# One over the q and k norms through DRAM and broadcast loads instead of TensorE broadcasts, attention three slots later

## What was changed

The rows of one over the norms leave in two goes. The first four q chunks and k are finished behind slot 17 (root at slot 17, reciprocal at slot 18), the other four behind slot 23. For each go SyncE stores the 128 x 512 rows to DRAM, waits for that store, and loads rows back with broadcast over 64 partitions: q's into `rbuf`, k's into `ptbuf` and `pbuf[1]`, in eight loads and then four. VectorE multiplies k at slot 26, q at slots 27 and 30, from SBUF. The ten broadcast products are gone, and so is `selT`; the factor 1/8 that it held is in `sel` and in the root's bias. Attention runs from slot 32 instead of 29. The next tile's mean runs at slot 52 instead of 55, between pairs 6 and 7: ScalarE copies the mean to SBUF, and the scores of pair 7 wait until the variance has left PSUM.

```diff
+            def store_norms(t, a):
+                SY.wait_ge(v_rrows, 2 * t + a + 1)
+                SY.dma_start(out=rr_dram[a].rearrange("g r t -> (g r) t"), in_=rows).then_inc(d_rr, 16)
+                SY.wait_ge(d_rr, 32 * t + 16 * a + 16)
+
+            def load_k_norms(t):
+                if t > 0:
+                    SY.wait_ge(t_pv, NPAIR * t)
+                for c in range(2):
+                    for par in range(2):
+                        SY.dma_start(out=KNORM[c][64 * par:64 * par + 64, :],
+                                     in_=rr_dram[0][c, 4 + par, :].unsqueeze(0).broadcast_to([64, TILE])
+                                     ).then_inc(d_kn, 16)
+
+            def load_q_norms(t, a):
+                for par in range(2):
+                    for hi in range(2):
+                        c = 2 * a + 4 * hi
+                        SY.dma_start(out=R3[64 * par:64 * par + 64, c:c + 2, :],
+                                     in_=rr_dram[a][2 * hi:2 * hi + 2, 2 * a + par, :].unsqueeze(0).broadcast_to(
+                                         [64, 2, TILE])).then_inc(d_qn[a], 16)
...
                     if 9 + g < SLOTS * NT and 9 + g != 7:
                         load(9 + g)
+                    if k == 19:
+                        store_norms(t, 0)
+                        load_q_norms(t, 0)
+                        load_k_norms(t)
+                    if k == 25:
+                        store_norms(t, 1)
+                        load_q_norms(t, 1)
...
             def qk(t, p):
                 if p == 0:
                     T.wait_ge(v_app, 10 * t + 10)
+                elif p == 7 and t + 1 < NT:
+                    T.wait_ge(v_var, t + 3)
...
-                    if k == 25:
-                        T.wait_ge(v_rrows, t + 1)
-                        T.wait_ge(s_v, t + 1)
-                        rms_bcast(0, 2, psX[:, 0:512])
-                        rms_bcast(1, 2, psX[:, 512:1024])
-                        rms_bcast(2, 0, psY[:, 0:512])
-                        rms_bcast(3, 0, psZ[:, 512:1024]).then_inc(t_rb, 1)
-                    if k == 26:
...
-                    if k == 27:
...
-                    if 29 <= k <= 50 and (k - 29) % 3 == 0:
-                        qk(t, (k - 29) // 3)
                     if 32 <= k <= 53 and (k - 32) % 3 == 0:
-                        transposes(t, (k - 32) // 3)
...
+                        qk(t, (k - 32) // 3)
+                    if 35 <= k <= 56 and (k - 35) % 3 == 0:
+                        transposes(t, (k - 35) // 3)
+                    if 36 <= k <= 57 and (k - 36) % 3 == 0:
+                        pv(t, (k - 36) // 3)
+                    if k == 52 and t + 1 < NT:
+                        T.wait_ge(v_sub, NPAIR * t + 7)
                         ln_stat(t + 1)
...
-                    if k == 24:
-                        V.wait_ge(s_rrows, t + 1)
+                    if k in (18, 24):
+                        V.wait_ge(s_rrows, 2 * t + (1 if k == 18 else 2))
                         V.reciprocal(rows, rows).then_inc(v_rrows, 1)
...
+                    if k in (27, 30):
+                        a = (27, 30).index(k)
+                        V.wait_ge(d_qn[a], 64 * (t + 1))
+                        for c in ((0, 1, 4, 5), (2, 3, 6, 7))[a]:
+                            V.scalar_tensor_tensor(Q3[:, c, :], Q3[:, c, :], qnw[:, 0:1], R3[:, c, :],
+                                                   op0=ALU.mult, op1=ALU.mult).then_inc(v_app, 1)
...
             def ln_m2(t):
                 S.wait_ge(t_stat, t + 2)
-                S.activation(stat, psX[:, 0:512], AF.Square).then_inc(s_m2, 1)
+                S.copy(XK3[:, 2, :], psX[:, 0:512])
+                S.activation(XK3[:, 1, :], psX[:, 0:512], AF.Square).then_inc(s_m2, 1)
```

More of the change, by code:

```diff
@@ L75, in _consts @@
     sel = np.zeros((128, 3 * 32), dtype=np.float32)
-    selT = np.zeros((128, 3 * 128), dtype=np.float32)
     blk = np.zeros((128, 128), dtype=np.float32)
@@ L80, in _consts @@
         for a in range(3):
-            sel[p, 32 * a + 2 * a + par] = 1.0 / 64.0
-            for g in range(4):
-                selT[32 * g + 2 * a + par, 128 * a + p] = 1.0 if a == 2 else 0.125
+            sel[p, 32 * a + 2 * a + par] = 1.0 / 64.0 if a == 2 else 1.0
         blk[p, 64 * par: 64 * par + 64] = 1.0 / 64.0
-    c["sel"], c["selT"], c["blk"] = sel, selT, blk
+    c["sel"], c["blk"] = sel, blk
     return c
@@ L95, in build_program @@
     w_sum = nc.dram_tensor("w_sum", [NB * 4 * 128, 1024], F32, kind="Internal").ap()
+    rr_dram = [nc.dram_tensor("rr%d" % i, [4, 32, TILE], F32, kind="Internal").ap() for i in range(2)]
     c_ident = inp("c_ident", [128, 128])
@@ L99, in build_program @@
     c_sel = inp("c_sel", [128, 96])
-    c_selT = inp("c_selT", [128, 384])
     c_blk = inp("c_blk", [128, 128])
@@ L105, in build_program @@
     c_muk = inp("c_muk", [128, NCH])
-    c_scal = inp("c_scal", [128, 2])
+    c_scal = inp("c_scal", [128, 3])
     sb = lambda name, shape: nc.alloc_sbuf_tensor(name, shape, F32).ap()
@@ L132, in build_program @@
     sel = sb("sel", [128, 96])
-    selT = sb("selT", [128, 384])
     blk = sb("blk", [128, 128])
@@ L139, in build_program @@
     muk = sb("muk", [128, NCH])
-    scal = sb("scal", [128, 2])
+    scal = sb("scal", [128, 3])
     xhbuf = sb("xhbuf", [128, NCH * HALO])
@@ L153, in build_program @@
     EPS_RM = scal[:, 1:2]
+    EPS_ROWS = scal[:, 2:3]
     chunks = lambda b, w: b.rearrange("p (c t) -> p c t", t=w)
@@ L174, in build_program @@
     SRC = {"xn": XN, "xk": XK3, "xr": XR3, "ka": KA, "o": Q3}
-    BCAST = [psX[:, 0:512], psX[:, 512:1024], psY[:, 0:512], psZ[:, 512:1024]]
+    KNORM = [ptbuf, pbuf[1]]
     stat = pbuf[0][:, 0:512]
@@ L210, in build_program @@
         t_seg, t_stat, t_halo, t_kvh, t_khms = sem("t_seg"), sem("t_stat"), sem("t_halo"), sem("t_kvh"), sem("t_khms")
-        t_vtr, t_krms, t_qrms, t_rb = sem("t_vtr"), sem("t_krms"), sem("t_qrms"), sem("t_rb")
+        t_vtr, t_krms, t_qrms = sem("t_vtr"), sem("t_krms"), sem("t_qrms")
+        d_rr, d_kn = sem("d_rr"), sem("d_kn")
+        d_qn = [sem("d_qn0"), sem("d_qn1")]
         t_qk, t_tr, t_pv = sem("t_qk"), sem("t_tr"), sem("t_pv")
@@ L282, in sync_program @@
             load(5)
-            for dst, src in [(muk, c_muk), (mur, c_mur), (ident, c_ident), (sel, c_sel), (selT, c_selT),
+            for dst, src in [(muk, c_muk), (mur, c_mur), (ident, c_ident), (sel, c_sel),
                              (blk, c_blk), (qnw, c_qnw), (knw, c_knw)]:
@@ L442, in rms_rows @@
                                 start=first, stop=last, tile_position=(0, 32 * group), skip_group_check=True)
[L444 to L447, removed]
             def kv_halo(m):
@@ L485, in tensor_program @@
                     if t == 0 and k == 3:
-                        T.wait_ge(d_const, 16 * 8)
+                        T.wait_ge(d_const, 16 * 7)
                         T.wait_ge(s_khsq, 1)
@@ L512, in tensor_program @@
                         for group, ci in enumerate((0, 1, 4, 5)):
-                            rms_rows(ci, 0, group, group >= 2, False)
+                            mm = rms_rows(ci, 0, group, group >= 2, True)
+                        mm.then_inc(t_qrms, 1)
                     if k == 23:
                         T.wait_ge(s_qsq, 4 * t + 4)
+                        T.wait_ge(s_rrows, 2 * t + 1)
                         for group, ci in enumerate((2, 3, 6, 7)):
-                            mm = rms_rows(ci, 1, group, False, True)
+                            mm = rms_rows(ci, 1, group, True, True)
@@ L532, in tensor_program @@
-                    if k == 27:
-                        T.wait_ge(v_app, 10 * t + 8)
-                        rms_bcast(0, 1, psX[:, 0:512])
-                        rms_bcast(1, 1, psX[:, 512:1024]).then_inc(t_rb, 1)
-                    if 29 <= k <= 50 and (k - 29) % 3 == 0:
-                        qk(t, (k - 29) // 3)
-                    if 32 <= k <= 53 and (k - 32) % 3 == 0:
-                        transposes(t, (k - 32) // 3)
-                    if 33 <= k <= 54 and (k - 33) % 3 == 0:
-                        pv(t, (k - 33) // 3)
@@ L542, in tensor_program @@
-                    if k == 55 and t + 1 < NT:
-                        T.wait_ge(v_sub, NPAIR * (t + 1))
+                    if 32 <= k <= 53 and (k - 32) % 3 == 0:
+                        qk(t, (k - 32) // 3)
[5 more added lines that the diff above has]
+                        T.wait_ge(v_sub, NPAIR * t + 7)
@@ L585, in ln_var @@
                 V.wait_ge(s_m2, t + 2)
-                V.tensor_tensor(stat, psX[:, 512:1024], stat, op=ALU.subtract).then_inc(v_var, 1)
+                V.tensor_tensor(XK3[:, 1, :], psX[:, 512:1024], XK3[:, 1, :], op=ALU.subtract).then_inc(v_var, 1)
             def ln_rstd(t):
                 V.wait_ge(s_std, t + 2)
-                V.reciprocal(stat, stat)
+                V.reciprocal(XK3[:, 1, :], XK3[:, 1, :])
             def ln_center(t, half):
```

(60 more changed lines are left out.)

## The computation

```
xn = layernorm(x)
q, k, v = xn @ wq.T (16 heads of 64), xn @ wk.T, xn @ wv.T (4 heads of 64)
q = q * rsqrt(mean(q*q, per head) + 0.01) * q_norm_w        # k the same with k_norm_w
attn = softmax(q.k / 8 + alibi, each query sees itself and 16 keys before)
out1 = (attn @ v) @ wo.T
xr, xk = mu * xn + (1 - mu) * previous token's xn
out2 = sigmoid(xr @ W_r.T) * (relu(xk @ W_k.T)**2 @ W_v.T)
y = x + out1 + out2
```

## Where the time went without the edit

| what | before |
|---|---|
| time, median of 3 (lowest to highest) | 1222.54 us (1222.52 to 1224.32) |
| profiled execution, its time; span of its slowest core | 1223.46 us; 1221.9 us |
| TensorE busy | 1200.0 us, 98% |
| VectorE busy | 610.0 us, 50% |
| ScalarE, GpSimd busy | 258.1 us, 135.4 us |
| granted TensorE clock, mean of each core | 0.996 to 0.999 |
| DMA moved | 194.60 MB, mean 159 GB/s |
| share of the chain that ended last | PE 95%, VectorE with its sequencer 3%, DMA 1% |

### Its profile

The page is one execution under the profiler, slowest core; times in us unless marked ns, Lnnn a source line. Parts: engine busy times, 40 slices in busy tenths (PEclk is TensorE's granted clock), DMA queues, the critical chain, the costliest instruction groups (busy, mean ns, idle before and its releaser), DMA issues.

```text
span 1221.9 us, 20758 instructions; the slowest of 8 cores (1217.6 to 1221.9 us)
## 1 busy us (share of the span) xinstructions
PE 1200.0 (98%) x7958; PEld 1012.7 (83%) x7958; DVE 610.0 (50%) x747; ACT 258.1 (21%) x359; POOL 135.4 (11%) x84
## 2 busy tenths in 40 slices
PE   5999999999999999999999999999999999999998
PEld 5788788888888878888888878888888887888887
DVE  5856666758841345554652154563655125535131
ACT  2011234410001124431001113542000112244000
POOL 0000000034300000004420000002422000000341
PEclk9999999999999999999999999999999999999999
DMA  6554454454884444364677444436466453446551
GB/s 182 190 172 160 163 168 149 138 209 164 244 247 140 142 132 123 128 199 140 172 194 221 139 135 136 125 122 204 150 184 187 138 154 122 124 137 182 152 149 52
DMA packets 67055, 194.60 MB, mean 159 GB/s; under 512 B 8080, under 2 KB 18960, under 8 KB 66960
## 3 DMA queue, kind: packets, MB, share of 16 engines
q1 hardware_dynamic: 65776, 193.22, 50.8%
q10 hardware_dynamic: 1184, 0.07, 0.1%
HBM read 161.80 MB, written 31.46 MB: 158 GB/s over the span
## 4 chain that ended last, share of the span: by engine, by line
PE 95%; DVE 2%; DVEq 1%; DMA 1%; issue 1%; ACT 0%; POOLq 0%; ACTq 0%; SPq 0%
PE psC L396 37%; PE psB L396 25%; PE psA L396 24%; PE psX L412 2%; PE psZ L435 2%; PE psY L422 1%; DVEq L776 1%; PE psX L445 1%; PE psZ L441 1%; DMA xbuf<-xin 1%; PE psY L463 0%; PE psZ L501 0%; PE psX L501 0%; PE psZ L455 0%; PE psY L465 0%
## 5 line engine op out<-in xcount | busy, mean ns | idle before, releaser
L396 PE MATMUL psC<-t,ring 128*128 128x256 f32 x2112 | 482.3, 381 | 0.8 <-DVE u2buf L644 0.5
L396 PEld LDWEIGHTS psC<-t,ring 128*128 128x128 f32 x2112 | 398.8, 190 | 64.1 <-issue 10.8
L396 PE MATMUL psB<-t,ring 128*128 128x256 f32 x704 | 160.4, 381 | 0.0
L396 PEld LDWEIGHTS psB<-t,ring 128*128 128x128 f32 x704 | 132.1, 190 | 24.2 <-issue 7.1
L396 PE MATMUL psA<-xnbuf,ring 128*128 128x256 f32 x640 | 147.1, 383 | 0.9 <-ACT s1buf L883 0.9
L396 PEld LDWEIGHTS psA<-xnbuf,ring 128*128 128x128 f32 x640 | 121.8, 191 | 19.3 <-issue 2.0
L883 ACT COPY s1buf<-psA 128x512 f32<-128x512 f32 x44 | 25.8, 586 | 437.3 <-PE psA L396 390.0
L656 DVE TENSOR_TENSOR c22buf<-s1buf,psC 128x512 f32<-128x512 f32 x44 | 30.3, 688 | 158.1 <-PE psC L396 157.8
L1027 POOL TENSOR_TENSOR rbuf<-rbuf,xrbuf 128x512 f32<-128x512 f32 x8 | 10.1, 1267 | 885.8 <-DVE rbuf L649 885.8
L644 DVE TENSOR_TENSOR u2buf<-s1buf,psC 128x512 f32<-128x512 f32 x44 | 30.3, 688 | 121.7 <-PE psC L396 120.1
L396 PE MATMUL psB<-xnbuf,ring 128*128 128x256 f32 x320 | 72.4, 378 | 0.0
(11 more groups left out here) (179 smaller groups left out, 1218.5 us busy)
## 6 DMA issues: line engine op xcount, KB each, us to landing
ring<-w_raw SPq DMA_DIRECT2D x132, 512.0 KB, 4.0
ring<-w_sum SPq DMA_DIRECT2D x132, 512.0 KB, 3.9
w_sum<-ring SPq DMA_DIRECT2D x44, 512.0 KB, 4.1
xrbuf<-xin SPq DMA_DIRECT2D x16, 512.0 KB, 9.7
yout<-rbuf SPq DMA_DIRECT2D x32, 256.0 KB, 5.2
xbuf<-xin SPq DMA_DIRECT2D x6, 1024.0 KB, 9.5
aux<-w_raw SPq DMA_DIRECT2D x11, 512.0 KB, 6.1
xbuf<-xin SPq DMA_DIRECT2D x8, 256.0 KB, 9.2
```

The costliest lines, as they stand in the source:

```text
L396: mm = T.matmul(bank[:, co, :], w[:, 256 * ch + 128 * co: 256 * ch + 128 * co + 128], mov[:, ch, :], start=(s in (0, 1, 4) and ch == 0 and ...
```

## A guess before measuring

TensorE, busy for 98% of the span, was taken to bound the kernel: 1222.5 - 15.4 for removed products + 1 for waits = 1208 us, 8 times in 10 between 1204.5 and 1214.

## Timing with the edit

The edit cost 0.77% of the run time.

The changed kernel measured 1232.9 us (1232.71 to 1234.02) beside 1223.15 us for the kernel before: a ratio of 1.0077, 95% interval 1.0059 to 1.0095, slower where faster was forecast. This number can't be understood without one fact: in each of the five runs of the changed kernel, and by its time (1250.27 us) in one of the five of the kernel before, some pairs of cores were granted a lower TensorE clock, and the slowest core of the changed kernel, which is the metric, was always one of them.

A forecast was written before the change was run, and what follows sets the result against it.

The forecast's parts named there:

- every row of the sum: At a tile's three insert places on TensorE: 1.07 + 1.07 + 1.11 + 0.60 = 3.85 us a tile, all saved.
- The way to a slower kernel that the prediction did name: SyncE's queue: store waits and loads make weights or operands late by 6 us a tile, about 1232 us; slower: chance 0.05.
- the room of the removed products: Ten broadcast products between TensorE segments: 3.85 us a tile, 15.4 us for four tiles, all of it goes.
- the longer segment behind each insert: At three places a tile, a segment behind an insert lasts 3.65 us, not 3.45: 0.20 us each.
- moving these: Moving attention and the next tile's mean leaves the number of inserts as it was.
- 1 us in all for such waits: Allowance over the kernel for TensorE waits, such as late weights or the variance wait before pair 7: 1 us.
- weights are ordered nine slots ahead: Weight loads lead by over 31 us at 3.45 us a slot, so they should still come in time.
- tile 0's weight sums: Their operands might come late behind SyncE's store waits and loads, part of the 6 us a tile risk.
- where 4 had been estimated: SyncE standing still for the first go: 4 us, besides 8 to 10 us of transfer; less for the second.
- the reciprocal: One more reciprocal of 3.35 us a tile on VectorE, half idle, with about a slot of slack in slot 18.

## Looking back

### Why the prediction was wrong, and where it was right

**The measured outcome is TensorE's clock, not the work that the change moved.** In the runs that gave 1232.9 us, pairs of cores were granted 0.81 of the full clock for about 160 us, from 35 to 195 us of the span; a segment then takes 4.20 us in place of 3.45, and some 38 of them cost 28.5 us. In the profiled execution two cores stayed at 0.999 and 0.998 and ended at 1202.3 and 1208.5 us, the other six at 1229 to 1231 us. The same program run again beside the kernel before, with all cores at 0.996 or more, took 1210.3 to 1213.1 us, a ratio of 0.9907 (0.9893 to 0.9920): 11.4 us faster, and inside the range that was forecast. The fall comes at 35 us, some 80 us before the first slot that the change touches; loading the dropped constant again at its old place did not keep it away, and the kernel before had a pair at the same mean clock in some runs too (0.972 to 0.975, 1248.67 us; no trace of such a run was kept). So a lower clock also comes without the change. Whether the change makes it likelier is open: it fell in 12 of 27 runs of kernels without the ten products, 5 of them the first five, and in 14 of 61 of kernels with them.

The level 0.81 lies between TensorE's two levels of 1.2 and 2.4 GHz. The Trainium skill, "TensorE: Matmul & The Clock Gate", section "Part 1: The HAM clock gate" (under "Seeing it yourself"), describes a peak-current limiter that takes a whole die to 13/16 of the clock once three of its cores run dense products, and holds it while the load lasts. The level agrees (0.81), and one run of the kernel before, with a constant loaded later, looks like it: four cores of one die at 0.814 or 0.815 in the mean, 1469.52 us. The rest does not agree here: on one die of the changed kernel two cores had 0.973 and two 0.998 or more, the clock came back at 195 us with TensorE full, and in 58 of the 83 executions with a clock on record all eight cores had a mean of 0.994 or more. What sets it off no run here shows.

**The step that failed first: every row of the sum was read at full clock, and nothing in it or in the range stood for a lower one.** The mean clocks of before, 0.996 to 0.999, were taken for the changed kernel's without a reason; the runs showed six cores at 0.972 or 0.973 and 28.5 us lost by it. The way to a slower kernel that the prediction did name, weights late in SyncE's queue by 6 us a tile, gave 1232 us, but it meets the measured 1232.9 us by coincidence: in the lower clock the slowest core was busy for 94.92 of the 95 us from 100 to 195 us and lost nothing to late weights there.

**Right: the room of the removed products.** It was forecast as 3.85 us a tile, 15.4 us in all: the time of the inserted products and the longer segment behind each insert. With ten unused products put back at the old slots the kernel took 1224.17 us, level with the kernel before (ratio 1.0005), and the core that ended first ended at 1216.5 us in place of 1201.0 us, 15.5 us later. That run keeps attention and the next tile's mean at their new places, so moving these gave nothing, as forecast.

**Mis-sized: "1 us in all for such waits".** At full clock the kernel kept 11.4 of 15.4 us, so the slowest core gave back about 4. One core of the repeat lost nothing between 135 and 185 us and ended at 1201.0 us; the slowest stood idle for 5.7 us there and ended at 1210.8 us, 3.4 us of the difference being older than the change's first slot. The prediction argued that weights are ordered nine slots ahead and so come in time. It named tile 0's weight sums as a risk, but gave them no term of their own; there VectorE uses an operand only two slots after its load. That load took 13.53 us in place of a median of 3.9, VectorE stood 7.10 us, and TensorE's operands came late behind it. The cause is the broadcast loads, not SyncE standing still, although its second standstill lasted some 13 us on that core (130.88 to 144.10 us) where 4 had been estimated. Without SyncE's wait for the stores the time stayed at 1211.5 us; without the broadcast loads in tile 0 the idle time there fell to 0.04 or 0.05 us on every core. Yet that kernel was no faster (1209.4 to 1212.6 us at full clock): in its trace the slowest core waited 6.3 us in tile 1 for q's rows, whose last load took 13.56 us. The wait moved instead of going. With the ten products back the weight load was late as well (12.23 us on the slowest core), but cost at most 0.84 us of idle time: the products fill the time in which TensorE otherwise stands.

**Right: the reciprocal.** The second one of 3.35 us a tile on VectorE delayed no segment on the core that ended at 1202.3 us; the chain around it holds TensorE alone in all four tiles.

### What to carry to other kernels

Look at the granted clock of each core before a difference is explained: where some cores sit near 0.97 in the mean and others near 1.00, compare cores and stretches of equal clock, and measure both kernels again. Work taken from the engine that sets the time pays at the room it held between its neighbours, here 15.4 us forecast and 15.5 found on the least core. But what replaces it must be checked for the shortest lead of anything that shares its queue, not the usual one, and on the slowest core; a wait removed in one tile can come up in the next.

### What was not expected of the hardware

- A granted clock of 0.81 for about 160 us on pairs of cores, with the neighbours on the same die at 1.00, and a return with no pause of TensorE.
- Loads that read 2 KB rows of DRAM for 64 partitions each fill all 16 DMA engines at 65 GB/s (share 1.01, 408 to 412 us on the slowest core of the kernel without these loads in tile 0); weight loads and stores reach 405 GB/s at a share of 1.00 (160 to 164 us on the slowest core of the repeat). In every pair of that repeat one core lost more in 135 to 185 us than the other; that the two cores hinder each other in these loads is likely, but was only argued.
- Behind an idle time of 4.0 us of TensorE a segment took 6.74 us, and behind one of 6.3 us (with the scores of a pair between) 5.47 us, in place of 3.45. In both the granted clock had fallen to 0.50, the 1.2 GHz level, and was back at 1.00 from 155 and 457 us on. Such a wait of TensorE cost up to 3.3 us more than its own length.
